# Reordering the first batch's preparation, masking the last three quads on TensorE, and exchanging the routers' banks

**Profile.** How to read it: one execution, slowest core, us unless ns; L and a number is a source line. 1 busy time by engine, 2 the same in 40 slices (tenths; PEclk the granted TensorE clock), 3 DMA queues, 4 the chain that set the end, 5 groups by cost and what they waited for, 6 DMA issues and landing times.

```text
span 499.8 us, 9450 instructions
## 1 busy us (share of the span) xinstructions
PE 451.6 (90%) x3311; PEld 249.6 (50%) x3311; DVE 349.3 (70%) x757; ACT 286.2 (57%) x547; POOL 255.8 (51%) x430
## 2 busy tenths in 40 slices
PE   7786899999987799999988999999799999999784
PEld 3343444554543344555554566565566465764242
DVE  6678687676588968877977787667675766667351
ACT  1423477666763457666757766558464656555441
POOL 5204364343451278777784336556454737456540
PEclk9898899999997989999999999999899999999669
DMA  8370355532222333444456258256445627243390
GB/s 222 110 146 5 117 160 149 153 102 70 70 73 78 100 94 95 127 121 138 123 154 169 72 157 213 58 143 165 106 106 153 160 67 183 75 86 62 87 258 23
DMA packets 63545, 59.35 MB, mean 119 GB/s; under 512 B 10322, under 2 KB 51974, under 8 KB 63498
## 3 DMA queue, kind: packets, MB, share of 16 engines
q1 hardware_dynamic: 55648, 54.99, 38.6%
q0 software_dynamic: 6656, 3.38, 5.4%
q10 hardware_dynamic: 1194, 0.38, 0.3%
HBM read 34.57 MB, written 26.90 MB: 123 GB/s over the span
## 4 chain that ended last, share of the span: by engine, by line
PE 66%; DVE 13%; ACT 7%; issue 7%; DMA 3%; POOL 2%; SPq 1%; POOLq 0%; DVEq 0%; ACTq 0%
PE bank L1190 14%; PE bank L1171 11%; PE bank L1151 10%; PE bank L1236 6%; PE bank L1228 5%; PE bank L1111 4%; DVE rmax L578 4%; PE bank L1156 4%; ACT probs L1032 3%; PE bank L1133 2%; PE bank L1118 2%; PE bank L1210 2%; PE bank L1358 1%; DVE dsp L449 1%; PE bank L1127 1%
## 5 line engine op out<-in xcount | busy, mean ns | idle before, releaser
L578 DVE TENSOR_REDUCE rmax<-bank 128x1 f32<-128x384 f32 (+3 forms) x352 | 213.5, 635 | 95.0 <-PE bank L1156 93.6
L1032 ACT ACTIVATE probs<-bank 128x512 f32<-128x512 f32 x320 | 185.5, 602 | 140.1 <-PE bank L1171 116.1
L856 POOL TENSOR_SCALAR_AFFINE_SELECT probs<-probs 128x256 f32<-128x256 f32 (+1 forms) x250 | 102.7, 528 | 162.0 <-ACT probs L1032 161.4
L1151 PE MATMUL bank<-K,Q 72*128 72x512 bf16 (+3 forms) x512 | 125.9, 304 | 12.1 <-DVE rmax L578 11.2
L1171 PE MATMUL bank<-Q,K 74*128 74x512 bf16 (+3 forms) x512 | 126.1, 310 | 10.6 <-ACT probs L1032 9.9
L1156 PE MATMUL bank<-maskb,identb 128*128 128x128 bf16 (+2 forms) x352 | 86.9, 247 | 0.0
L1190 PE MATMUL bank<-probs,vaug 128*32 128x512 f32 (+3 forms) x1024 | 82.4, 466 | 1.3 <-POOL probs L856 1.3
L1171 PEld LDWEIGHTS bank<-Q,K 74*128 74x128 bf16 x512 | 45.1, 100 | 74.8 <-ACT probs L1032 33.8
L826 POOL DMA_INDIRECT slot_rows<-xrow,slot x64 | 63.9, 998 | 22.5 <-issue 17.3
L1151 PEld LDWEIGHTS bank<-K,Q 72*128 72x128 bf16 x512 | 43.1, 99 | 42.0 <-DVE rmax L578 20.3
L1190 PEld LDWEIGHTS bank<-probs,vaug 128*32 128x32 f32 x1024 | 31.6, 115 | 52.1 <-issue 42.6
(11 more groups left out here) (142 smaller groups left out, 436.4 us busy)
## 6 DMA issues: line engine op xcount, KB each, us to landing
Q<-q_dram SPq DMA_DIRECT2D x31, 288.0 KB
K<-k_dram SPq DMA_DIRECT2D x93, 96.0 KB
o_dram<-osb SPq DMA_DIRECT2D x28, 256.0 KB, 4.5
q_dram<-parts SPq DMA_DIRECT2D x8, 384.0 KB
k_dram<-parts SPq DMA_DIRECT2D x24, 128.0 KB
ffn_rows<-w2s SPq DMA_DIRECT2D x9, 256.0 KB, 3.6
slot_rows<-w2s SPq DMA_DIRECT2D x8, 264.0 KB, 4.3
dsp<-slot_rows SPq DMA_DIRECT2D x8, 264.0 KB, 3.6
```

The source lines that it names most:

```text
L578: v.tensor_reduce(rmax[:, j % 2, :].rearrange("p (h t) -> p h t", t=TS)[:, heads[0]:heads[-1] + 1, qt], bank_a[n % 3][:, 0:len(heads) * ke ...
L856: p.affine_select(out=tile, in_=tile, compare_op=ALU.is_ge, fill=0.0, base=0, pattern=[[0, tiles], [1, P]], channel_multiplier=-1).then_in ...
L1032: a.activation(probs[:, j % 2, u * 512:(u + 1) * 512], bank_b[u % 2][:], ACT.Exp, scale=SCALE).then_inc(s["exp_done"], 1)
L1151: t.matmul(bank[:, i * keys:(i + 1) * keys], Q[0:MROW, j, h, qt * P:(qt + 1) * P], K[0:MROW, j, h, 0:keys], start=(i == 0), stop=False, sk ...
```

**Starting point.**

- median of 3 runs: 502.9 us (502.53 to 509.58)
- profiled execution: 502.17 us, span 499.8 us
- TensorE busy: 451.6 us (90%)
- VectorE busy: 349.3 us (70%)
- ScalarE busy: 286.2 us (57%)
- GpSimd busy: 255.8 us (51%)
- chain of work that ended last: TensorE 66%, VectorE 13%, ScalarE 7%, issue 7%, DMA 3%, GpSimd 2%
- TensorE clock granted, 20 to 22 us: 0.50 of full
- TensorE clock granted, 46 to 50 us: 0.60, then 0.50
- TensorE clock granted, 470 to 475 us: 0.50

**Computes.**

```python
xn = layernorm(x)                                   # x: 8 x 512 x 128, float32
q, k, v = heads(xn @ Wq), heads(xn @ Wk), heads(xn @ Wv)   # 16 heads of 8
s = rope(q) @ rope(k).T / 8 ** 0.5, causal
attn = softmax(s) @ v @ Wo
logits = relu(xn @ rw1 + rb1) @ rw2 + rb2           # router, 8 experts, top 2, 512 slots each
ffn = sum over the two of prob * (relu(xn @ ew1[e] + eb1[e]) @ ew2[e] + eb2[e])
out = x + attn + ffn
```

**Change tried.** Ahead of the loop, the first projection of batch 1 (query) is made before the spread matmuls instead of after the first scores, followed by four matmuls on ones whose result is not used. On VectorE the rotation that belongs to it, the statistics of batch 2 and its normalisation move forward, into the spread copies and the first row maxima. GpSimd fills the spread matrix with 6 copies instead of 18, and before it keeps batch 0's rows. Quads 29, 30 and 31 join those whose second scores TensorE masks. The routers' hidden layers begin in the other of their two banks, and the wait for the kept logits goes with the bank, from the first hidden matmul to the second.

```diff
--- before.py
+++ after.py
@@ -60,7 +60,7 @@
     A_AT = [0, 1, 2, 3, 4, 5, 5, 6, 7, 8, 9]
     AHEAD = 7
-    WARM = 16
+    WARM = (16, 4)
     A_AT_FIRST = [2, 3, 3, 4, 5, 5, 6, 7, 8, 8, 9]
@@ -79,7 +79,7 @@
     SCATTERS = [(k, t) for k in range(2) for t in range(NT)]
     SCATTER_FROM, SCATTER_TO = ROUTED + 18, EXPERT_AT[0] - 12
-    MASKED_BY_PE = range(8, 15)
+    MASKED_BY_PE = [*range(8, 15), 29, 30, 31]
     FFN_AT = [(2, 0), (2, 2), (2, 4), (2, 8), (3, 0), (3, 1), (3, 7), (3, 8)]
     ZEROED = [(0, 0, 5), (0, 1, 6), (0, 2, 6)]
@@ -757,22 +757,23 @@
             v.tensor_copy(maskb[:], amask).then_inc(s["masks_cast"], 1)
             dve.wait_ge(s["ident_loaded"], 16)
             v.tensor_copy(identb[:], ident[:]).then_inc(s["masks_cast"], 1)
+            ropes_first(1, 0, bank_proj, bank_misc)
             for m in range(1, len(LED), 2):
                 dve.wait_ge(s["spread_ready"], m + 1)
                 rows, found = first_rows(m)
                 v.tensor_copy(rows, found).then_inc(s["placed_dve"], 1)
+                if m == 1:
+                    moments(2)
             for a in range(NA):
                 rowmax(0, 0, a)
+                if a == 3:
+                    normalise(2)
                 if a == 8:
                     keep_logits(0)
             negate(0, 0)
-            for w in range(2):
-                ropes_first(1, w, bank_proj, bank_misc)
-            moments(2)
+            ropes_first(1, 1, bank_proj, bank_misc)
             for a in range(AHEAD):
                 rowmax(0, 1, a)
-                if a == 2:
-                    normalise(2)
             for b in range(B):
                 body(b)
             scale_o(2)
@@ -878,19 +879,20 @@
             p.memset(spread[:], 0.0).then_inc(s["ones_set"], 1)
             pool.wait_ge(s["sums_init"], 2)
             root(0)
-            keep_xn(0)
-            root(1)
             pool.wait_ge(s["ident_loaded"], 16)
             pool.wait_ge(s["ones_set"], 2)
             channels = ident[:].rearrange("p (d h) -> p h d", h=HEADS)[:, 0:4, :]
             for i in range(PARTS):
-                for w in range(2):
-                    rows = spread[:, w, i].rearrange("p h (i d k) -> p h i d k", i=PARTS, k=PARTS)
-                    for copy in range(PARTS):
-                        taken = rows[:, :, i, :, copy] if w == 0 else rows[:, :, copy, :, i]
-                        p.tensor_copy(taken, channels).then_inc(s["spread_set"], 1)
+                rows = spread[:, 0, i].rearrange("p h (i d k) -> p h i d k", i=PARTS, k=PARTS)[:, :, i]
+                taken = channels.rearrange("p h (d o) -> p h d o", o=1).broadcast_to([P, 4, DK, PARTS])
+                p.tensor_copy(rows, taken).then_inc(s["spread_set"], 1)
+                rows = spread[:, 1, i].rearrange("p h (i d k) -> p h i d k", i=PARTS, k=PARTS)[:, :, :, :, i]
+                taken = channels.rearrange("p h (o d) -> p h o d", o=1).broadcast_to([P, 4, PARTS, DK])
+                p.tensor_copy(rows, taken).then_inc(s["spread_set"], 1)
+            keep_xn(0)
+            root(1)
             keep_xn(1)
             root(2)
             for w in range(2):
@@ -1008,7 +1010,7 @@
                         copy_xnT(r, bank_misc)
                     if k in ROUTER_HIDDEN:
                         h = ROUTER_HIDDEN.index(k)
-                        router_relu(r, h, (bank_proj, bank_misc)[h % 2])
+                        router_relu(r, h, (bank_misc, bank_proj)[h % 2])
                     if k == LOGITS:
                         copy_lgT(r, bank_proj)
                 routing(n)
@@ -1253,9 +1255,9 @@
                         turn_xn(r, bank_misc)
                     if k in ROUTER_HIDDEN:
                         h = ROUTER_HIDDEN.index(k)
-                        if h == 0:
+                        if h == 1:
                             pe.wait_ge(s["lg_kept"], r)
-                        router_hidden(r, h, (bank_proj, bank_misc)[h % 2])
+                        router_hidden(r, h, (bank_misc, bank_proj)[h % 2])
                     if k == LOGITS:
                         router_out(r, bank_proj)
                     if k == SUM:
@@ -1320,11 +1322,15 @@
                         if last and j > 1 and u == 2:
                             turn_o(j - 2)
+            def warm(bank, times):
+                for i in range(times):
+                    t.matmul(bank[:].rearrange("p (o n) -> p o n", n=P), onesb[:],
+                             onesb[:].rearrange("p (o n) -> p o n", o=1).broadcast_to([P, TS, P]), start=True, stop=True)
             pe.wait_ge(s["onesb_set"], 1)
-            for i in range(WARM):
-                t.matmul(bank_b[1][:].rearrange("p (o n) -> p o n", n=P), onesb[:],
-                         onesb[:].rearrange("p (o n) -> p o n", o=1).broadcast_to([P, TS, P]), start=True, stop=True)
+            warm(bank_b[1], WARM[0])
             pe.wait_ge(s["ident_loaded"], 16)
             pe.wait_ge(s["bias_loaded"], 32)
             t.transpose(bank_misc[:, 0:HJ * (E + 1)], bias_rows[:], ident[0:HJ * (E + 1), 0:HJ * (E + 1)]).then_inc(s["biases_ready"], 1)
@@ -1346,7 +1352,10 @@
             pe.wait_ge(s["attn_loaded"], 16 * 3)
             pe.wait_ge(s["sin_mul"], 2)
             project_v(0, bank_o)
-            pe.wait_ge(s["spread_set"], 2 * TERMS)
+            pe.wait_ge(s["rope_mul"], 2)
+            project_first(1, 0, bank_proj, bank_misc)
+            warm(bank_a[1], WARM[1])
+            pe.wait_ge(s["spread_set"], 2 * PARTS)
             for m, (w, h) in enumerate(LED):
                 if h == 0:
                     pe.wait_ge(s["part3"], w + 1)
@@ -1365,19 +1374,18 @@
                 if a in (1, 2):
                     router_hidden(0, a + 1, bank_b[(a + 1) % 2])
                 if a == 4:
-                    pe.wait_ge(s["xnT_copied"], 2)
+                    pe.wait_ge(s["sin_mul"], 3)
                     router_out(0, bank_misc)
                 if a == 6:
                     pe.wait_ge(s["v_copied"], 1)
                     sum_logits(0)
-            project_first(1, 0, bank_proj, bank_misc)
+            pe.wait_ge(s["rope_mul"], 3)
+            pe.wait_ge(s["lgT_copied"], 1)
+            project_first(1, 1, bank_proj, bank_misc)
             pe.wait_ge(s["lg_kept"], 1)
             turn_max(0, 0)
-            router_hidden(1, 0, bank_b[0])
-            pe.wait_ge(s["rope_mul"], 3)
-            pe.wait_ge(s["sin_mul"], 3)
-            project_first(1, 1, bank_proj, bank_misc)
-            router_hidden(1, 1, bank_b[1])
+            for h in range(2):
+                router_hidden(1, h, bank_b[h % 2])
             for a in range(AHEAD):
                 scores_a(0, 1, a)
                 if a in (1, 3):
```

**Effect.** Change in run time: -3.5%.

The changed kernel took 486.01 us (median of 5 runs, 482.71 to 488.46) against 502.9 us for the kernel before (median of 5, 501.69 to 509.58) in the same comparison: ratio 0.9652, 95% interval 0.959 to 0.9715. That is 16.9 us, where 7.5 us were forecast. The profiled execution took 482.71 us, span 481.0 us; the mean clock granted to TensorE was 0.981, against 0.956 before.

What follows compares the result with a forecast made beforehand. At the start and end TensorE was taken to wait on late engines, so gains there reach the end. Start 5, routers 1 and end 1.5 sum to 7.5 us off 502.9: 495.4 us, range 490.5 to 500.

Steps and rivals of the forecast that it cites:

- The start: Stretch ahead of the loop: gains on spread, normalisation, rope and statistics, less a loss on VectorE, together 5 us.
- The spread's term: Idle gap before the 24 spread matmuls, filled by batch 1's first projection and four warming matmuls: about 1 us back.
- The charge of 1 us: At the start: 1 us lost again, VectorE being fuller during the first rowmax steps and batch 1's parts due earlier.
- The 5 us for normalisation, rotation and statistics: At the start, moved into VectorE's waits with GpSimd idle: 3 us for the normalisation, 2 us for the rest.
- The routers: Wait on the kept logits, mostly ahead of the first hidden matmul, moves one unit later with banks exchanged: about 1 us.
- The end: Last quads: shorter negation 2 us, last mask 0.5 us, less 1 us for added mask matmuls: net 1.5 us.
- as forecast (2 us): At the end: the 2.57 us negation beside GpSimd's masks should take well under 1 us without them, gaining 2 us.
- The charge of 1 us for the mask matmuls: At the end: 30 extra mask matmuls on TensorE, existing ones showing 0.252 us each, overlapped, cost 1 us in all.
- The half us for the last mask: At the end: removing GpSimd's last mask, estimated from 0.41 us of GpSimd behind the last exponential, gives 0.5 us.
- The way to the other side: Fuller VectorE delays first rowmax steps by all it gains; masks cost 7.5 us, routers and end return 3: about 507 us.

Runs made afterwards that it cites:

- the repeated run: The whole changed kernel timed again, unaltered, beside the kernel before on the second chip: 487.94 us, ratio 0.9708.

**Why the time fell twice as far as predicted.**

**The main cause is the start.** VectorE's statistics, normalisation and first rotation now fill its waits, so TensorE's standstill of 3.88 us ahead of quad 0's second scores is gone. In the two traces of the changed kernel, 10.4 of 18.8 us and 10.6 of 14.5 us were won when quad 0's output was copied, some 1.2 us of it at the routers. Between the negation of quad 0's row maxima and the first second score the kernel before took 12.89 us and the changed kernel 6.49 us. With statistics and normalisation moved alone this stretch took 8.33 us in both traces, and with the whole change but for these two, 8.13 us: each half takes away most of the same standstill, so their gains, 4.6 and 4.8 us, do not add to more than 6.4 us. In time, the normalisation put back late cost the changed kernel 3.8 us on one chip (491.76 us for 487.94 us); the whole change without the exchange of the banks gave 12.7 of its 14.5 us, and statistics, normalisation and masks together 9.1 us.

**The start was forecast at 5 us; the step that failed is the sum of its terms.** It added waits: 1 us for the spread, 3 us for a shorter normalisation, 2 us for rotation and statistics in idle time, and 1 us lost again because VectorE gets fuller. At the first second score the changed kernel was already 7.6 us ahead (7.8 us in the repeated run). The spread's term held: the first score matmul came 27.01 - 25.80 = 1.2 us earlier. It is the price of the lower clock at the spread, and in one of five traces with the old order the clock did not fall there and that matmul came at 25.71 us. The charge of 1 us was not paid: the negation of quad 0's maxima, behind the fuller row of maxima, was 36.14 - 34.94 = 1.2 us earlier too. The 5 us for normalisation, rotation and statistics measured 6.4 us. And no term stood for the clock. The kernel before ran at a granted 0.56 from 48 to 54 us, behind its standstill; eight router matmuls took 1.94 us there and 1.07 us after the change. From the first second score to the copy of quad 0's output, with the old order of the routers' banks, the kernel before took 34.3 us, and three executions that kept the full clock (the start's order alone, the same with the masks, the normalisation alone) 32.9 to 33.0 us: 1.3 us more. The table ahead of the prediction showed the half clock; the sum did not use it.

**In time, each part alone came near its own forecast; the whole did not.** With the start's order alone the kernel's ratio was 0.9893, about 5.3 us where 5 us were forecast; the banks alone, 0.9966, about 1.7 us for 1 us; the masks alone, 0.9963, about 1.9 us for 1.5 us. These add up to some 9 us, the whole change measured 14.5 and 16.9 us. So it is the size of the whole, and not of any part timed by itself, that contradicts the forecast, and the traces show for it what the paragraphs around this one say: waits that were worth more than was counted, and a clock that no term held. The parts were timed on another chip than the repeated whole, each with an interval of about 2.5 us to either side, so how much the parts gain from one another stays open.

**The routers were forecast at 1 us, rightly in the trace.** The idle time before their hidden matmuls was 1.8 us in the four traces with the banks exchanged and 2.9 to 3.0 us in the six with the banks of before. The rest of the wait only changed from the kept logits to the copy of the turned rows. In the time it couldn't be shown: banks alone 0.9966, interval 0.9925 to 1.0008.

**The end was forecast at 1.5 us net; its traces gave 2.7 to 5.5 us.** That is what the six traces with quads 29 to 31 masked by TensorE gained between quad 28 and the last output. About 2.1 us of it are the masks' own: from the last hidden activation of the experts to quad 29's product with V all six took 25.8 us, and the four traces with these masks on GpSimd 27.8 to 28.1 us. The negation went from 2.57 to 0.17 us and TensorE's standstill of 2.06 us behind it was gone, as forecast (2 us). The charge of 1 us for the mask matmuls was about right as far as it can be read: quad 28's last exponential was 453.78 - 440.09 = 13.7 us earlier, quad 29's last 462.56 - 449.49 = 13.1 us, so quad 29's masks cost 0.6 us. The half us for the last mask was wrong, an overlap that was missed: TensorE idled 1.25 us before the last product with V before and after, because GpSimd's mask and ScalarE's copy of quad 30's output ended at the same time, 489.23 us; the 0.41 us that the forecast used belong to an earlier mask, at 484.99 us. The rest of the end moves with the clock, which no term held: the product with V of quad 29 took 4.50 us at a granted 0.51 in the kernel before and 2.36 us at 1.00 after. But in three traces with the masks moved it still took 4.0 us, and these gained 4.7 to 5.5 us, so that product's clock does not decide the end by itself. From this product to the last output, traces with the masks moved took 17.0 to 19.7 us and traces with the masks untouched 17.5 to 20.4 us; of the latter, one gained 3.0 us at its end and the other two nothing. How much of the end beyond 2.1 us belongs to the masks is not settled.

**The way to the other side did not happen.** That way, told as the strongest in the prediction, had the fuller VectorE delay the first row maxima by all that it gains, and the 30 mask matmuls cost their whole 7.5 us, for about 507 us. The first maxima were done 1.2 us earlier instead, and one quad's ten mask matmuls, 2.5 us by their own records, delayed it by 0.6 us.

**What stays open.** Between quad 0 and quad 28 the first profile gained another 3.3 us and the repeated one 1.2 us; the other seven traces lay between 1.2 us lost and 2.2 us gained there. Nothing in the change was seen to act there; where the half clock falls in the routing stretch differs from trace to trace, and its share wasn't isolated. That the parts timed alone multiply to 0.982 and the whole gave 0.9652 and 0.9708 may mean that the gains help one another, but the chips differed, and the start alone was not timed beside the whole.

**What to carry to other kernels.**

Where the profile shows a granted clock of one half behind a standstill, price the standstill and the slow stretch behind it together: with the normalisation put back late, the first second score came only 1.3 us later than in the changed kernel, but quad 0's output 5.4 us later. Look for short VectorE work that runs long beside a busy GpSimd, and move it to where GpSimd is idle, even if VectorE has no less to do. When a wait is taken away, ask which one ends next: the last mask and most of the routers' wait were replaced at the same spot.

**What the runs showed of the hardware that was not expected.**

Short VectorE instructions grew many times over beside GpSimd. A negation of 16 columns took 2.57 us in the kernel before and 2.55 us with the start alone, while GpSimd worked through masks, and 0.17 us without them. In the kernel before it ended, at 466.13 us, in the midst of this group of masks, and had started beside others:

```profile
464.49 2.75 POOL L856 TENSOR_SCALAR_AFFINE_SELECT probs<-probs 128x256 f32<-128x256 f32 x7
```

The Trainium skill, in "SBUF — State Buffer", section "SBUF: two separate sides", says that a VectorE instruction in a mode that uses two ports, or with two inputs from SBUF, and a GpSimd instruction share a pair of ports under an exclusive lock, and that whichever starts first holds it for its whole instruction. No run here shows in which mode the negation ran. The direction agrees with this trace; the length doesn't by that rule alone, since one of the masks takes about 0.4 us and the negation lasted through several.

TensorE's fall to 1.2 GHz did not need a long standstill, nor did it come every time. With the normalisation late it came at about 44 us, behind an idle gap of 1.58 us. One and the same start, with the normalisation moved alone, was granted 1.00 in one profile and 0.75 in another between 48 and 54 us, with idle gaps of 0.65 us and 0.88 to 0.95 us in both. And behind the same gap of 2.58 us ahead of the spread matmuls the clock fell to 0.50 in four traces and stayed at 1.00 in a fifth: 24 matmuls took 7.0 us in one of the four, and in the fifth they were done 1.3 us sooner.
